# Attention in a four-phase kernel: the maxima quad behind the first score matmul, and one row maximum over four banks

**Trace summary.** The page is one execution under the profiler, slowest core; times in us unless marked ns, Lnnn a source line. Parts: engine busy times, 40 slices in busy tenths (PEclk is TensorE's granted clock), DMA queues, the critical chain, the costliest instruction groups (busy, mean ns, idle before and its releaser), DMA issues. The chain is left out here.

```text
span 3097.6 us, 56217 instructions
## 1 busy us (share of the span) xinstructions
PE 2346.9 (76%) x14892; PEld 1128.6 (36%) x14893; DVE 1774.6 (57%) x3240; ACT 1715.7 (55%) x3947; POOL 1317.2 (43%) x1535
## 2 busy tenths in 40 slices
PE   1488888887888865898806888888888887499983
PEld 0122222222222254888701222222222223488873
DVE  3567767776676353233366676776676663432234
ACT  0166666666666623565502676667677665165652
POOL 1266666666666527460741211212212100665246
PEclk9999999999999967999955999999999997599997
DMA  6434433433433122232313543433433422133224
GB/s 186 114 75 98 103 87 86 114 87 77 123 87 73 32 74 84 88 109 59 100 39 99 125 91 73 121 91 76 124 90 73 124 52 62 47 108 92 78 81 119
DMA packets 335248, 280.43 MB, mean 91 GB/s; under 512 B 47288, under 2 KB 318488, under 8 KB 335128
## 3 DMA queue, kind: packets, MB, share of 16 engines
q1 hardware_dynamic: 318760, 245.60, 31.8%
q0 software_dynamic: 16384, 33.59, 3.5%
HBM read 153.20 MB, written 123.95 MB: 89 GB/s over the span
## 5 line engine op out<-in xcount | busy, mean ns | idle before, releaser
L816 DVE TENSOR_REDUCE aa_row_max<-aa_a_ps 128x2 f32<-128x1024 f32 x512 | 602.0, 1220 | 282.5 <-PE aa_a_ps L564 281.8
L816 DVE TENSOR_REDUCE ab_row_max<-ab_a_ps 128x2 f32<-128x1024 f32 x512 | 602.1, 1220 | 278.4 <-PE ab_a_ps L564 276.1
L658 ACT ACTIVATE aa_probs<-aa_b_ps 128x512 f32<-128x512 f32 x1024 | 566.4, 598 | 319.7 <-PE aa_b_ps L580 317.2
L658 ACT ACTIVATE ab_probs<-ab_b_ps 128x512 f32<-128x512 f32 x1024 | 566.4, 598 | 305.7 <-PE ab_b_ps L580 303.2
L738 POOL TENSOR_TENSOR aa_probs<-aa_probs,aa_band 128x576 f32<-128x576 f32 x256 | 359.3, 1404 | 293.4 <-ACT aa_probs L658 293.4
L1364 ACT ACTIVATE f_hiddenT<-f_up_ps,f_small_cols 128x128 f32<-128x128 f32 x1192 | 340.0, 368 | 226.4 <-PE f_down_ps L1319 213.7
L580 PE MATMUL ab_b_ps<-ab_q_stack,ab_k_stack 99*128 99x512 bf16 x1024 | 358.6, 399 | 92.8 <-ACT ab_probs L658 74.4
L580 PE MATMUL aa_b_ps<-aa_q_stack,aa_k_stack 99*128 99x512 bf16 x1024 | 355.9, 396 | 95.4 <-ACT aa_probs L658 76.7
L1239 POOL DMA_INDIRECT f_row_space<-results_dram,f_slot_of x256 | 244.1, 953 | 302.5 <-DMA results_dram<-f_ys 226.0
L1310 PE MATMUL f_up_ps<-f_xsT,f_w_now 128*128 128x128 f32 x2384 | 340.7, 288 | 24.0 <-DVE f_w_now L1510 20.2
L1319 PE MATMUL f_down_ps<-f_w,f_hiddenT 128*128 x2384 | 315.8, 276 | 3.5 <-ACT f_hiddenT L1364 3.5
(11 more groups left out here) (245 smaller groups left out, 2264.1 us busy)
## 6 DMA issues: line engine op xcount, KB each, us to landing
f_xs<-sorted_dram SPq DMA_DIRECT2D x298, 64.0 KB
results_dram<-f_ys SPq DMA_DIRECT2D x298, 64.0 KB
aa_q_parts_dram<-aa_q_parts SPq DMA_DIRECT2D x48, 384.0 KB
aa_k_stack<-aa_k_parts_dram SPq DMA_DIRECT2D x96, 192.0 KB
aa_q_stack<-aa_q_parts_dram SPq DMA_DIRECT2D x96, 192.0 KB
ab_q_parts_dram<-ab_q_parts SPq DMA_DIRECT2D x48, 384.0 KB, 7.1
ab_k_stack<-ab_k_parts_dram SPq DMA_DIRECT2D x96, 192.0 KB
ab_q_stack<-ab_q_parts_dram SPq DMA_DIRECT2D x96, 192.0 KB
```

Of the source, the lines that this page charges most:

```text
L658: nc.scalar.activation(probs[:, slot % (2 * GROUP), c, :], b_ps[:, c % 2, :], ACT.Exp).then_inc(exp_done, 1)
L816: nc.vector.reduce_max(by_head[:, GROUP * g + 2 * i:GROUP * g + 2 * i + 2, c], a_ps[:, 2 * i:2 * i + 2, :], AX.X).then_inc(max_taken, 1)
```

**Old kernel.**

| what | value |
|---|---|
| time, median of 3 runs | 3098.0 us (3097.82 to 3098.3) |
| profiled execution: its own time, its span | 3099.42 us, 3097.6 us |
| TensorE busy | 2346.9 us (76%) |
| VectorE busy | 1774.6 us (57%) |
| ScalarE busy | 1715.7 us (55%) |
| GpSimd busy | 1317.2 us (43%) |
| mean granted TensorE clock | 0.917 of full speed |

**Task.**

```python
scores = jnp.einsum('bhqd,bhkd->bhqk', q * scale, k)
scores = scores + position_bias * 8.0          # first layer only
attn = jax.nn.softmax(scores.astype(jnp.float32), axis=-1)
ctx_out = jnp.einsum('bhqk,bhkd->bhqd', attn, v)
return ctx_out.transpose(0, 2, 1, 3).reshape(B, S, N_EMBD) @ Wo + bo
```

**Change tried.** Five things change together. The maxima quad is issued behind the first score matmul of a slot instead of the second, as one group with one semaphore count instead of two halves. VectorE reduces all four banks in one operation instead of two, and the next quad waits for that one. The value products move behind the third score matmul (in each fourth slot they stay behind the fourth). The spare uses move from the end of a slot to behind the second score matmul. The tables that say in which slot each spare use, its reader and its helpers run are redrawn. In the diff, SPARE_USES entries are (slot, use, stage), SCALAR_SIDE entries (slot, tile, use, stage).

```diff
 SPARE_USES = [
-    (1, "xT", "front"), (2, "max_hi", "B"), (3, "q", "front"), (5, "k", "front"), (6, "heads1", "tail"),
-    (7, "v", "A"), (8, "outT", "tail"), (9, "max_lo", "A"), (10, "y", "tail"), (13, "heads0", "B"),
+    (0, "max_hi", "B"), (2, "xT", "front"), (3, "q", "front"), (5, "k", "front"), (6, "heads1", "tail"),
+    (8, "max_lo", "A"), (9, "v", "A"), (10, "outT", "tail"), (12, "y", "tail"), (14, "heads0", "B"),
 ]
 SCALAR_SIDE = [
-    (2, 0, "xT", "front"), (4, 0, "q", "front"), (4, 2, "q_high", "front"), (5, 2, "q_mid", "front"),
-    (6, 0, "k", "front"), (6, 2, "k_high", "front"), (8, 0, "k_mid", "front"), (8, 2, "v", "A"),
-    (9, 0, "outT", "tail"),
+    (2, 1, "xT", "front"), (3, 1, "q", "front"), (3, 2, "q_high", "front"), (4, 1, "q_mid", "front"),
+    (5, 1, "k", "front"), (5, 2, "k_high", "front"), (6, 1, "k_mid", "front"), (9, 1, "v", "A"),
+    (10, 1, "outT", "tail"),
 ]
 VECTOR_SIDE = [
-    (3, "max_hi", "B"), (7, "heads1", "tail"), (10, "max_lo", "A"), (11, "y.0", "tail"), (12, "y.1", "tail"),
-    (13, "y.2", "tail"), (14, "heads0", "B"),
+    (0, "max_hi", "B"), (6, "heads1", "tail"), (8, "max_lo", "A"), (12, "y.0", "tail"), (13, "y.1", "tail"),
+    (14, "heads0", "B"), (15, "y.2", "tail"),
 ]
-REST_SLOTS = {5: 0, 7: 1}
-LAST_PART_SLOTS = {6: 0, 9: 1}
+REST_SLOTS = {3: 0, 5: 1}
+LAST_PART_SLOTS = {4: 0, 6: 1}
...
                 def maxima_scores(st, par, slot):
                     g, c = slot // TILES, slot % TILES
+                    wait(pe, max_taken, st.at(lambda s: QUADS * (s + 1) + slot))
                     for j in range(GROUP):
-                        if j % 2 == 0:
-                            wait(pe, max_taken, st.at(lambda s: PAIRS * (s + 1) + 2 * slot + j // 2 - 1))
...
-                        if j % 2 == 1:
-                            last.then_inc(a_full, 1)
+                    last.then_inc(a_full, 1)
...
-                            if c == 1 and on("A"):
+                            if c == 0 and on("A"):
                                 maxima_scores(st, par, slot)
-                            if c == (TILES - 1 if slot % GROUP == 0 else 1):
+                            if c == 1:
+                                for at, what, stage in SPARE_USES:
+                                    if at == slot and on(stage):
+                                        spare_use(st, what, par)
+                            if c == (TILES - 1 if slot % GROUP == 0 else 2):
                                 value_products(st, par, on, slot)
-                        for at, what, stage in SPARE_USES:
-                            if at == slot and on(stage):
-                                spare_use(st, what, par)
...
-                        if on("B") and slot == 3:
+                        if on("B") and slot == 1:
                             split_max(st, 1)
-                        if on("A") and slot == 11:
+                        if on("A") and slot == 9:
                             split_max(st, 0)
...
-                        for i in range(2):
-                            if on("A"):
-                                dve.wait_ge(a_full, st.at(lambda s: PAIRS * (s + 1) + 2 * slot + i + 1))
+                        if on("A"):
+                            dve.wait_ge(a_full, st.at(lambda s: QUADS * (s + 1) + slot + 1))
...
-                                nc.vector.reduce_max(by_head[:, GROUP * g + 2 * i:GROUP * g + 2 * i + 2, c],
-                                                     a_ps[:, 2 * i:2 * i + 2, :], AX.X).then_inc(max_taken, 1)
+                            nc.vector.reduce_max(by_head[:, GROUP * g:GROUP * (g + 1), c], a_ps[:],
+                                                 AX.X).then_inc(max_taken, 1)
```

More of the change, by code:

```diff
@@ L389, in attention_phase @@
         half = HEADS // 2
-        PAIRS = HEADS * TILES // 2
+        QUADS = HEADS * TILES // GROUP
         def steps(eng, step, unrolled=2):
@@ L463, in step @@
                         wait_apart(sp, parts_stored, st.at(lambda s: 16 * per_store * (s + 3)), passed)
-                        wait(sp, a_full, st.at(lambda s: PAIRS * (s + 1)))
+                        wait(sp, a_full, st.at(lambda s: QUADS * (s + 1)))
                         load_strips(par)
@@ L491, in spare_use @@
                         if what == "max_lo":
-                            pe.wait_ge(max_taken, st.at(lambda s: PAIRS * (s + 1) + PAIRS // 2))
+                            pe.wait_ge(max_taken, st.at(lambda s: QUADS * (s + 1) + QUADS // 2))
                             src = row_max[:, 0:half * TILES]
                         else:
-                            pe.wait_ge(max_taken, st.at(lambda s: PAIRS * (s + 1)))
+                            pe.wait_ge(max_taken, st.at(lambda s: QUADS * (s + 1)))
                             src = row_max[:, half * TILES:HEADS * TILES]
@@ L810, in step @@
                     for slot in range(SLOTS):
-                        for i in range(2):
-                            if on("A"):
-                                dve.wait_ge(a_full, st.at(lambda s: PAIRS * (s + 1) + 2 * slot + i + 1))
-                                g, c = slot // TILES, slot % TILES
-                                by_head = row_max[:].rearrange("p (h t) -> p h t", t=TILES)
-                                nc.vector.reduce_max(by_head[:, GROUP * g + 2 * i:GROUP * g + 2 * i + 2, c],
-                                                     a_ps[:, 2 * i:2 * i + 2, :], AX.X).then_inc(max_taken, 1)
+                        if on("A"):
+                            dve.wait_ge(a_full, st.at(lambda s: QUADS * (s + 1) + slot + 1))
+                            g, c = slot // TILES, slot % TILES
+                            by_head = row_max[:].rearrange("p (h t) -> p h t", t=TILES)
+                            nc.vector.reduce_max(by_head[:, GROUP * g:GROUP * (g + 1), c], a_ps[:],
+                                                 AX.X).then_inc(max_taken, 1)
                         for at, what, stage in VECTOR_SIDE:
```

**Estimate beforehand.** Bound: a ring through TensorE and ScalarE, no engine at its peak. VectorE's idle time gives 259 us, the single operation 56, less 115 of corrections: 200 us off, 2900 us, between 2845 and 2985.

**Outcome.** New time over old: 0.9427, so faster.

The changed kernel takes 2920.5 us (median of 4 runs, 2914.37 to 2927.06) against 3097.9 us before: the ratio is 0.9427, with a 95% interval of 0.9407 to 0.9448, so 177 us are gone. The prediction was 2900 us, between 2845 and 2985; the time lies inside.

The account below looks back on a forecast made before the run.

Parts of the forecast that it names:

- The ring through TensorE and ScalarE: Both attention phases: moving the quad behind the first score matmul cuts a plain slot from 3.20 to about 2.88 us.
- The spare uses' new place: Spare uses move into the space under the first two exponentials; their readers get a slot or more to finish.
- The single reduction: VectorE's maxima: one operation at an estimated 2.25 us where two take 2.36, saving 0.11 x 512 = 56 us.
- a step that loses its double buffering: The step that has maxima only: a correction of 15 us off the gain.
- The new ring from quad to reduction to quad: Four banks as one buffer: reduction 2.25, matmuls 0.39, hand-overs 0.2 us; 2.84 us a quad, 0.59 of it idle.
- VectorE's side work: VectorE's work besides the reductions in the attention phases was to add undiminished to the 2.84 us from quad to quad.
- The sum: VectorE's idle time before reductions, both phases: of 561 us for 512 quads 302 stay, so 259 go, before corrections.
- 115 us of corrections: Taken off the gain: spare matmuls 32, band-product waits 40, filling at the start 28, the maxima-only step 15 us.
- The first fill: Filling at the start, before reductions can run: a correction of 28 us off the gain.
- 40 booked: Biased attention phase: the wait for the band products at each quad's start, 40 us off the gain.
- The rival: Quad held behind score matmuls waiting for ScalarE, both rings in succession: 1.25 us idle a quad, 3160 us; slower 0.07.

**Why the prediction was right, and which terms were off.**

The forecast was 2900 us, 198 us down; the kernel came to 2920.5 us, 177 us down. The direction and the range held. The reasons were weighted wrongly: the ring that the forecast took for the bound is the smaller cause, and a saving that it booked is none for the kernel.

**The main cause.** The kernel before let TensorE wait for three late reads of VectorE. A single bank of PSUM is passed around for ten small uses in a step. In three places the next use stood one slot behind, while VectorE read the bank only after the row maxima of that next slot. TensorE, which works through its list in order, stood there for 55.6 us in the first attention phase and 55.7 in the second, and the score matmuls and exponentials behind it stood too. With nothing changed but these three reads, each one slot earlier, the kernel before takes 2958.2 us: 140 of the 177 us. The new order and the single reduction with the old spare uses and tables took 3012.6 us, 85 us less than before, and with the three reads earlier as well 2926.2 us, 86 us less again. So the reads alone give 140 us and the new order with the single reduction alone 85, and the two overlap. In the changed kernel each read falls in the slot of the use, and the next use comes a slot or more later, behind a quad that waits anyway for the reduction in front of that read; none of the three waits is left.

**The ring through TensorE and ScalarE.** The forecast called the ring of scores and exponentials the bound, and put the gain first on the quad leaving the gap between the second and the third score matmul, 3.20 to 2.88 us a plain slot. The plain slot came out at 2.87 us. But that is the second cause in size. With the quad alone moved the kernel takes 3036.1 us (62 us less) and plain slots take 3.03 us, so half of the gain in the slot needs the value products behind the third score matmul. And by TensorE's waits 38 of those 62 us are the same late reads, whose waits fell from 111.3 to 73.6 us because an earlier quad is reduced earlier. On top of the three early reads, the new order with the single reduction is worth 2958.2 - 2926.2 = 32 us, and by the ratios of the two runs 36 us.

**The spare uses' new place.** The forecast gave their move into the space under the first two exponentials as a gain, with later readers beside it, and no price for either. In the total the place has none that can be told: with the new order, the spare uses left at the ends of their old slots and the three reads made a slot earlier, the kernel takes 2926.2 us, the interval of its ratio (0.9409 to 0.9452) over that of the change (0.9407 to 0.9448). The reads are the part that counts; the forecast had the 1.11 us of wait for one of them, but not its sum over a phase. New place and redrawn slots do shift time between the phases: the first is 14 us longer with them and the second 13 us shorter.

**The single reduction.** This term failed. The forecast took one operation over four banks at 2.25 us and booked 0.11 x 512 = 56 us as saved. It takes 2.29 us, and the reductions' busy time fell by 31.1 us; the 25 us that are missing are more than the 21 us by which the total missed. It is also not a saving of the kernel: with the quad handed over and reduced in two halves again, in the new order, the kernel takes 2906.7 us, 14 us faster, and with the single reduction and hand-over alone in the old order 3103.5 us, 6 us slower. One buffer of four banks makes the quad wait for the whole reduction: TensorE's waits for it grew from 30.2 to 83.4 us over both phases, and with the halves they are 36.5. Of the 83.4 us, 61.0 lie in the first step of each phase, which makes maxima and no scores. That step grew from 40.0 to 48.2 us, 16.4 us in both phases, and takes 39.4 us with the halves. The forecast had this term, as a step that loses its double buffering, at 15 us.

The Trainium skill, page "Perfetto Trace Analysis", section "Matmuls", has independent matmul groups rotate through different banks, so that reading one out overlaps the next group's matmuls. The runs agree: with two halves in turn the first step of a phase takes 39.4 us instead of 48.2, and the kernel 14 us less.

**The new ring from quad to reduction to quad.** It was forecast at 2.84 us, 0.59 us of it idle. The plain slot shows 0.58 us idle, but by the other ring: with each reduction over half of the columns, 1.23 us long, plain slots still take 2.88 us. Where the new ring runs by itself, in the first step of a phase, it takes 3.01 us, 0.72 us of it idle; why more than in a plain slot, no run isolates. The kernel with the half reductions is 52 us faster, but of the 58.6 us in its profile 30.4 lie in the first step of the two phases. The forecast had VectorE's side work add to this ring undiminished; in the thirteen full steps of the second phase, side work and all, the short reduction gains 4 us.

**The sum.** VectorE's idle time before the reductions was to come to 302 us plus 115 us of corrections, 417; it came to 416.8 us. That agreement is partly luck. The first fill was booked at 28 us, but VectorE idles 26.7 and 26.4 us before the first quad of the two phases, 53 in all, so the other terms together came out 25 us lower than booked. Two corrections are borne out in size. One is the first step, above. The other is the first phase, where GpSimd's band products hold the value products: it now idles 228.8 us against 188.0 in the second, where the two were 282.5 and 278.4, so 37 us of difference are new, against 40 booked. The redrawn tables have a part in this. They issue two GpSimd subtractions of 1.16 us among the band products, and with the new order, the old tables and the early reads the two phases idle 208.9 and 196.7 us.

**The rival.** Score matmuls held behind the quad until the two rings ran one after the other, at 3160 us, did not come about: TensorE's waits for exponentials in the first phase fell from 71.2 to 26.8 us.

What stays open: why the three early reads give 140 us where the waits of the matmuls sum to 111. The slots show where the time went. The three slots of a step that held a late read took 4.52, 5.15 and 4.55 us and take 3.20 us each with the early reads, 4.62 us a step less, where the waits are 3.97 us a step. Why a slot lost about 0.2 us more than the wait in it, no run isolates; TensorE's weight loads show longer waits for the same reads than its matmuls, 30.9 + 23.3 + 22.5 = 76.7 us in the first phase against 55.6. A second part is the clock. In the second phase of the kernel before the granted clock of TensorE fell to 0.50 of full speed six times between 1700 and 2500 us, each time behind the longest of the three waits, 1.71 us, and a step with such a fall of 6.8 us took 59.5 to 59.7 us where most others took 57.2. With the early reads the mean granted clock of the phase rose from 0.95 to 0.97 of full speed. The clock was not tried alone.

**What to carry to other kernels.**

Where one buffer is passed around between engines with lists in order, add up the waits for its readers over a phase before any larger plan: a read that is one slot late costs the producer a wait in every step, and moving it is one number. When two matmul groups lie between the scores that feed one reader, put them in different gaps; and when several operations are joined into one, look at who waits for the first half of the result, since here 31 us less work on VectorE made the kernel 14 us slower, nearly all of it in the step that fills the pipeline, where nothing else hides the wait.

**What the runs showed of the hardware.**

Joining two row maxima of 128 x 1024 in PSUM into one of 128 x 2048 saved 31.1 us of VectorE's busy time over 512 quads, 0.06 us for each operation that is gone. The Trainium skill's page "Perfetto Trace Analysis", section "Optimizing Scalar/DVE Operations", puts the data-access overhead of a VectorE operation at about 0.125 us on PSUM; the saving measured here is half of that, and the measurement decides.

The granted TensorE clock falls in the attention phases for short stretches even where the engine is busy most of the time. Windows of 25 us in the second phase of the kernel before show 0.86 of full speed four times and 0.93 once between 1700 and 2450 us, and full speed in all others. Looked at closely, each is a stretch of 3.4 or 6.8 us at 0.50, the lower of the two levels (1.2 GHz, where full speed is 2.4 GHz), and each starts at most 1.2 us after TensorE had stood 1.71 us for the late read of the heads. One such place, the matmul and the window behind it (its busy us by engine, then the clock, 0.50):

```profile
1763.46 1.16 PE L508 MATMUL ab_spare<-ab_w,ab_x_normT 128*128 128x128 f32 x8 [1.71 <-DVE ab_heads_out L773]
1764.60:1771.40 6.80, 6.62 (x27) 1.59 (x24) 2.36 (x2) 3.92 (x8) 2.38 (x2) 0.50 1.07 236
```

Not each wait of 1.71 us is followed by a fall: there are 13 such waits between 1700 and 2500 us and six falls. In the changed kernel no window from 1665 to 2365 us is under full speed. In its first phase the clock falls to 0.50 for 3.4 us in seven steps between 340 and 680 us, each around a wait of 0.74 to 0.83 us for GpSimd's band products.
